# Sandwich of MoE, attention and MoE on one core: retimed half-slots, reordered first loads, and the causal mask of the first attention pass added on VectorE

**Profiler page.** The page is one execution under the profiler, slowest core; times in us unless marked ns, Lnnn a source line. Parts: engine busy times, 40 slices in busy tenths (PEclk is TensorE's granted clock), DMA queues, the critical chain, the costliest instruction groups (busy, mean ns, idle before and its releaser), DMA issues.

```text
span 1200.7 us, 22926 instructions
## 1 busy us (share of the span) xinstructions
PE 1161.9 (97%) x8321; PEld 701.3 (58%) x8321; DVE 817.4 (68%) x1577; ACT 577.9 (48%) x954; POOL 667.5 (56%) x737
## 2 busy tenths in 40 slices
PE   4899999998999999999999999999999999999998
PEld 2455555665556566566566665566665656656655
DVE  6888896668777777577677577677667555554444
ACT  3544544444554554654554555555555454333332
POOL 3545443367477577576676666666655545332232
PEclk9899999999999999999999999999999999999999
DMA  4311210000000000000000000000000000000000
GB/s 176 127 53 53 68 52 1 1 1 2 1 1 2 1 2 1 1 1 2 1 1 1 1 1 2 5 15 1 1 2 1 19 1 2 1 14 5 1 1 19
DMA packets 10108, 19.26 MB, mean 16 GB/s; under 512 B 2192, under 2 KB 6800, under 8 KB 10000
## 3 DMA queue, kind: packets, MB, share of 16 engines
q1 hardware_dynamic: 9136, 15.17, 3.8%
q10 hardware_dynamic: 864, 2.63, 0.6%
HBM read 15.70 MB, written 2.10 MB: 15 GB/s over the span
## 4 chain that ended last, share of the span: by engine, by line
PE 71%; DVE 5%; POOL 4%; issue 2%; ACT 1%; DVEq 0%; ACTq 0%; POOLq 0%
PE YB L302 21%; PE G L283 20%; PE U L283 20%; POOL RR L1125 2%; PE S L438 2%; PE S L464 1%; PE S L479 1%; PE S L370 1%; PE S L414 1%; PE S L416 1%; DVE TS L705 1%; PE S L410 1%; DVE TS L710 1%; POOL HS L1069 1%; DVE MXN L944 1%
## 5 line engine op out<-in xcount | busy, mean ns | idle before, releaser
L1069 POOL TENSOR_TENSOR HS<-TS,HS 128x512 f16<-128x512 f32 x256 | 300.1, 1172 | 411.1 <-ACT HS L538 409.8
L302 PE MATMUL YB<-W,HS 128*128 128x256 f16 x3036 | 374.6, 273 | 13.8 <-DVE X L726 12.8
L283 PE MATMUL G<-XS,W 128*128 128x512 f16 x1536 | 376.7, 381 | 0.6 <-ACT XS L568 0.4
L283 PE MATMUL U<-XS,W 128*128 128x512 f16 x1536 | 375.2, 380 | 0.0
L302 PEld LDWEIGHTS YB<-W,HS 128*128 128x128 f16 x3036 | 293.0, 98 | 90.3 <-DVE X L726 18.3
L705 DVE SCALAR_TENSOR_TENSOR TS<-TS,G 128x512 f32<-128x512 f32 x256 | 175.2, 684 | 227.7 <-ACT TS L531 227.5
L538 ACT ACTIVATE HS<-TS 128x512 f16<-128x512 f32 x256 | 161.1, 629 | 265.0 <-DVE TS L710 262.9
L531 ACT ACTIVATE TS<-G,TSC 128x512 f32<-128x512 f32 x256 | 175.5, 686 | 209.1 <-PE G L283 199.3
L283 PEld LDWEIGHTS U<-XS,W 128*128 128x128 f16 x1536 | 150.7, 98 | 183.1 <-issue 2.8
L283 PEld LDWEIGHTS G<-XS,W 128*128 128x128 f16 x1536 | 147.2, 98 | 133.3 <-issue 3.4
L710 DVE SCALAR_TENSOR_TENSOR TS<-TS,U 128x512 f32<-128x512 f32 x256 | 175.9, 687 | 28.8 <-DVE TS L705 1.4
(11 more groups left out here) (181 smaller groups left out, 877.8 us busy)
## 6 DMA issues: line engine op xcount, KB each, us to landing
room<-in_up SPq DMA_DIRECT2D x4, 512.0 KB, 3.2
out_y<-X SPq DMA_DIRECT2D x16, 128.0 KB, 1.7
X<-in_x SPq DMA_DIRECT2D x3, 512.0 KB, 5.6
room<-in_gate SPq DMA_DIRECT2D x3, 512.0 KB, 3.2
room<-in_down SPq DMA_DIRECT2D x3, 512.0 KB, 3.6
QKT<-in_gate SPq DMA_DIRECT2D x3, 512.0 KB, 3.6
QKT<-in_up SPq DMA_DIRECT2D x3, 512.0 KB, 3.3
QKT<-in_down SPq DMA_DIRECT2D x3, 512.0 KB, 4.1
```

The costliest lines, as they stand in the source:

```text
L283: mm = eng.matmul(bank[:, :], W[:, e, wl, jj, kk * I + m * P:kk * I + (m + 1) * P], flat(XS16[:, b % 2, xl, kk, :, :], 'cq'), start=q == 0 ...
L302: mm = eng.matmul(out, HS[:, j % 2, hl, kk, m * P:(m + 1) * P], W[:, e, wl, 2, kk * D:(kk + 1) * D], start=kk + hl + wl == 0, stop=kk == K ...
L1069: eng.tensor_tensor(HS[:, j % 2, 1, m, :], TS[:, k % 3, :], HS[:, j % 2, 0, m, :], ALU.subtract).then_inc(L['g_lo'].sem, 1)
```

**Starting point.**

| | before |
|---|---|
| median of 3 runs | 1202.97 us (1202.05 to 1203.33) |
| profiled execution | 1202.81 us, span 1200.7 us |
| TensorE busy | 1161.9 us (97%), 8321 matmuls |
| VectorE busy | 817.4 us (68%) |
| GpSimd busy | 667.5 us (56%) |
| ScalarE busy | 577.9 us (48%) |
| TensorE idle, 0 to 30 us | 16.9 us |
| TensorE idle, 30 to 60 us | 4.9 us |

**Task.**

```python
# x: (8, 256, 256) f32; layernorm without gain; D = 256
x = x + 0.5 * ffn(layernorm(x))      # ffn: 8 experts, all computed, weights by top-p 0.9 of softmax(x @ router_w.T)
x = x + attention(layernorm(x))
x = x + 0.5 * ffn(layernorm(x))      # the same ffn and weights

def ffn(x):                          # gate, up: (8, 512, 256); down: (8, 256, 512)
    for e in range(8):
        out += (silu(x @ gate_w[e].T) * (x @ up_w[e].T)) @ down_w[e].T * w[:, e:e+1]

def attention(x):                    # 16 heads and 4 key heads of 16 columns, causal over 256 positions
    q, k = rope(rms_norm(x @ Wq.T + bq)), rope(rms_norm(x @ Wk.T + bk))
    p = softmax(where(causal, q_gain * q @ k.T / 4, -inf))
    return (p @ v) @ Wo.T + bo
```

**Change tried.**

- The first pass's mask: `pe_max` no longer issues the two mask matmuls; `dve_max` adds MB and takes the maximum in one `tensor_tensor_reduce` for each head (128 columns for even tiles, 256 for odd ones), written back to the bank, where it had one `tensor_reduce` for a whole bank. MB holds a tile of zeros ahead of the mask. The copy of the maxima into the queries (`dve_mm`) moves one half-slot later.
- The half-slots of many pieces move by one to a few (preparation of experts 2, 7 and the q, k, v weights, the maxima, some layernorms, the routing, whose second part is split in two).
- The waits for the three shared banks are for those readers alone that read that bank.
- The first loads all go by SyncE's queue, gate weights of expert 0 ahead of the rest, up weights after the first four tiles of x have landed; experts 1 and 2 follow. The work ahead of half-slot 0 is reordered on each engine.
- LOW is bf16 and the router's remainder shares LG's memory.

```diff
-PREP = [-99, 0, 12, 24, 36, 47, 58, 69, 82]
+PREP = [-99, 0, 8, 24, 36, 47, 58, 72, 83]
...
-ATP = by_tile(108, 114, 16, 33)
+AT = {'at': (108, 114, 16, 33), 'qkv': (110, 116, 21, 39), 'qt': (117, 124, 30, 48), 'kt': (118, 125, 32, 48), 'q2': (125, 137, 48, 69)}
+MAX0 = (119, 122, 126, 128, 130, 132)
+MAXB = (37, 41, 50, 56, 59, 66)
+OUT = (5, 14)
+FTP0 = (3, 3, 6, 6)
+FIRST_FTP = (99, 102, 104, 109, 152, 152, 161, 161)
+FTP_LATER, ROUTE_LATER = (23, 24)
+ROUTE_FIRST = (0, 11, 112, 162)
+A_STEP = {'ax': 3, 'xl': 3, 'bo': 6}
+Q_STEP = {'rb1': 1, 'sq': 2, 'rb0': 2, 'rr': 3, 'r': 4, 'qn': 5, 'qz': 5, 'v': 5, 'qh': 6, 'ql': 7}
+I_STEP = {'eb': 1, 'ea': 1, 'ma': 2, 'ec': 3, 'hb': 2, 'mc': 3, 'ha': 3, 'lb': 3, 'hc': 4, 'la': 4, 'lc': 5, 'pv': 7, 'o': 8}
+R_STEP = {'r1': 1, 'ex': 1, 'r2': 1, 'r2b': 3, 'rank': 3, 'r3': 5}
+F_STEP = {'xn': 1, 'xh': 2, 'xl': 3}
+O_STEP = {'ot': 1, 'mm': 2, 'ad': 3}
+MM_STEP = 2
+W_FIRST = {'mx': 1, 'wt': 2, 'wr': 4, 'wb': 5, 'sc': 5, 'hi': 6, 'lo': 6}
+ATP, QKVP, QTP, KTP, QTP2 = (by_tile(c) for c in ('at', 'qkv', 'qt', 'kt', 'q2'))
 ATT = [s - 4 for s in ATP]
-QKVP = by_tile(110, 116, 21, BATCH + 3)
-QTP = by_tile(118, 124, 30, BATCH + 12)
-KTP = by_tile(118, 124, 32, BATCH + 12)
-QTP2 = by_tile(125, 136, BATCH + 12, BATCH + 33)
 MAXP, MAXS = ([], [])
 for t_ in range(NT):
-    a_ = FIRST + BATCH * (t_ // 2 - 1)
     MAXP += [(t_, j) for j in range(4 if t_ % 2 else 2)]
-    MAXS += [[120, 122], [126, 128, 130, 132]][t_] if t_ < 2 else [[a_ + 3, a_ + 5], [a_ + 14, a_ + 21, a_ + 23, a_ + 30]][t_ % 2]
+    part = slice(2, 6) if t_ % 2 else slice(0, 2)
+    MAXS += MAX0[part] if t_ < 2 else [FIRST + BATCH * (t_ // 2 - 2) + s for s in MAXB[part]]
 MAXN = [MAXP.index((t, 3 if t % 2 else 1)) for t in range(NT)]
-OUTP = [FIRST + BATCH * (t // 2 + 1) + (5, 14)[t % 2] for t in range(NT - 2)] + [ITEM[-1] + 9, ITEM[-1] + 13]
-FTP = [-99] * BT + [3 + c for c in range(BT)] + [98 + 3 * c for c in range(BT)] + [FIRST + 14, FIRST + 14, FIRST + 23, FIRST + 23]
-FTP += [FIRST + BATCH * (t // 2 + 1) + 23 for t in range(NT - 2)] + [OUTP[-1] + 8, OUTP[-1] + 8]
+OUTP = [FIRST + BATCH * (t // 2 + 1) + OUT[t % 2] for t in range(NT - 2)] + [ITEM[-1] + 9, ITEM[-1] + 13]
+FTP = [-99] * BT + list(FTP0) + list(FIRST_FTP)
+FTP += [FIRST + BATCH * (t // 2 + 1) + FTP_LATER for t in range(NT - 2)] + [OUTP[-1] + 8, OUTP[-1] + 8]
 TILE = [s - 4 - (f % 2 == 0 and f >= 3 * BT) for f, s in enumerate(FTP)]
-ROUTE = [3, 11, 112, FIRST + 25] + [FIRST + BATCH * (2 * b + 2) + 25 for b in range(NB - 1)] + [FTP[-1] + 2]
+ROUTE = list(ROUTE_FIRST) + [FIRST + BATCH * (2 * b + 2) + ROUTE_LATER for b in range(NB - 1)] + [FTP[-1] + 2]
...
-        MB = sb('MB', [P, P], F16)
-        LOW = sb('LOW', [P, E, E], F32)
+        MB = sb('MB', [P, 2, P], F16)
...
-            eng.wait_ge(*L['a_fc'].at(before(FTP[:3 * BT], s), 'xs'))
-            eng.wait_ge(*L['v_pv'].at(before(ITEM, s, 7), 'rd'))
+            f = max((f for f in range(3 * BT) if (f % 2 == 0 or f >= 2 * BT) and FTP[f] < s), default=-1)
+            eng.wait_ge(*L['a_fc'].at(f, 'xs'))
+            pv_read(eng, s, (0, 1))
...
+        def pv_read(eng, s, places):
+            i = max((i for i in range(NI) if i % 4 in places and ITEM[i] + I_STEP['pv'] < s), default=-1)
+            eng.wait_ge(*L['v_pv'].at(i, 'rd'))
...
                 for q in range(4):
                     kv = 2 * j + q // 2
                     for h, bank in ((0, S0), (1, S1)):
-                        eng.matmul(bank[:, q * P:(q + 1) * P], QT1[rows(h), 2 * kv + q % 2, :], keys[rows(h), 0, kv, :], start=q == 0, stop=False, skip_group_check=True, tile_position=(64 * h, 0))
-                for bank in (S0, S1):
-                    mm = eng.matmul(bank[:, :].rearrange('p (g k) -> p g k', g=G), ident16[:, :], MB[:, :].unsqueeze(1).broadcast_to([P, G, P]), start=False, stop=True, skip_group_check=True)
+                        mm = eng.matmul(bank[:, q * P:(q + 1) * P], QT1[rows(h), 2 * kv + q % 2, :], keys[rows(h), 0, kv, :], start=q == 0, stop=q == 3, skip_group_check=True, tile_position=(64 * h, 0))
+                        if q == 3:
+                            mm.then_inc(L['p_mx'].sem, 1)
...
+            for f in due(FTP[:2 * BT], s, 1):
+                act_fc(eng, f)
...
-            eng.wait_ge(*L['p_mx'].at(n, 'ab'))
+            eng.wait_ge(*L['p_mx'].at(n, 'b'))
             if j == 0:
                 eng.wait_ge(*L['v_mm'].at(t - 1, 'm2'))
+            if n == 0:
+                eng.wait_ge(s_i2, 2)
+            heads, width = (4, P) if t % 2 == 0 else (2, 2 * P)
+            mask = flat(MB[:, :, :], 'ak')[:, 2 * P - width:]
             for h, bank in ((0, S0), (1, S1)):
-                if t % 2 == 0:
-                    x, out = (bank[:, :].rearrange('p (a g k) -> p a g k', a=2, g=2), MXN[:, 2 * j:2 * j + 2, :, h])
-                else:
-                    x, out = (bank[:, :].rearrange('p (g k) -> p g k', g=2), MXN[:, j, :, h])
-                eng.tensor_reduce(out, x, AX.X, ALU.max, negate=True).then_inc(L['v_mp'].sem, 1)
+                for g in range(heads):
+                    out = MXN[:, 2 * j + g // 2, g % 2, h:h + 1] if t % 2 == 0 else MXN[:, j, g, h:h + 1]
+                    x = bank[:, g * width:(g + 1) * width]
+                    mx = eng.tensor_tensor_reduce(x, x, mask, -1.0, 3.0e38, ALU.add, ALU.min, out)
+                mx.then_inc(L['v_mp'].sem, 1)
...
+            for n in due(MAXS, s, MM_STEP):
                 if n in MAXN:
                     dve_mm(eng, MAXN.index(n))
...
-            eng.memset(MB[:, :], 0.0).then_inc(s_i1, 1)
+            eng.memset(MB[:, :, :], 0.0).then_inc(s_i1, 1)
             eng.wait_ge(s_i1, 8)
-            eng.affine_select(out=MB[:, :], in_=MB[:, :], compare_op=ALU.is_ge, fill=MASKED, base=0, pattern=[[-1, P]], channel_multiplier=1).then_inc(s_i2, 1)
+            eng.affine_select(out=MB[:, 1, :], in_=MB[:, 1, :], compare_op=ALU.is_ge, fill=MASKED, base=0, pattern=[[-1, P]], channel_multiplier=1).then_inc(s_i2, 1)
...
-            for i, (a, b) in enumerate(((0, 2), (2, 4), (4, 8))):
-                if i == 2:
-                    eng.dma_start(RAW[0][:, 1, :], d['up'][0]).then_inc(s_w[0][1], 16)
+            def x_load(i, a, b):
                 eng.dma_start(X[:, a:b, :], xt[:, a:b, :]).then_inc(s_x[i], 16)
-            for j in range(3):
-                sp_load(eng, j, 2)
+            x_load(0, 0, 2)
+            x_load(1, 2, 4)
+            sp_load(eng, 0, 0)
+            eng.wait_ge(s_x[1], 16)
+            sp_load(eng, 1, 0)
+            x_load(2, 4, 8)
+            sp_load(eng, 2, 0)
+            eng.dma_start(RW[:, :, :], d['rw']).then_inc(s_rw, 16)
+            for e in (1, 2):
+                for j in range(3):
+                    sp_load(eng, j, e)
+            for i in (3, 4):
+                x_load(i, (i - 1) * BT, i * BT)
             bc = lambda v: v.rearrange('(a n) -> a n', a=1).broadcast_to([P, v.shape[0]])
-            for i in (3, 4):
-                b = i - 1
-                eng.dma_start(X[:, b * BT:(b + 1) * BT, :], xt[:, b * BT:(b + 1) * BT, :]).then_inc(s_x[i], 16)
...
-            for e in range(2):
-                for j in range(3):
-                    if e or j != 1:
-                        eng.dma_start(RAW[e][:, j, :], d[('gate', 'up', 'down')[j]][e]).then_inc(s_w[e][j], 16)
-                if e == 0:
-                    eng.dma_start(RW[:, :, :], d['rw']).then_inc(s_rw, 16)
             for f in range(BT):
                 act_fx(eng, f)
-            for j in range(2):
-                act_fc(eng, 2 * j)
-                act_fc(eng, 2 * j + 1)
-                act_w(eng, 0, j)
+            act_fc(eng, 0)
+            act_w(eng, 0, 0)
+            for f in range(1, BT):
+                act_fc(eng, f)
+            act_w(eng, 0, 1)
...
-            for f in range(BT, BT + 2):
-                dve_f_stats(eng, f)
             dve_wr0(eng, 1)
             dve_scale0(eng, 1)
             dve_lo(eng, 0, 0)
-            for f in range(BT + 2, 2 * BT):
+            for f in range(BT, 2 * BT):
...
-            for f in range(2):
-                pe_ftp(eng, f, FTP[0])
             pe_wb0(eng, 0)
-            for f in range(2, BT):
+            for f in range(BT - 1):
                 pe_ftp(eng, f, FTP[0])
             pe_wt0(eng, 1)
+            pe_ftp(eng, BT - 1, FTP[0])
             pe_wb0(eng, 1)
```

More of the change, by code:

```diff
@@ L56, with by_tile @@
 ITEM = [FIRST + PER * i for i in range(NI)]
-def by_tile(first, second, even, odd):
+def by_tile(name):
+    first, second, even, odd = AT[name]
     slots = [first, second]
@@ L115, in sem, with flat @@
             return ctx.enter_context(nc.semaphore(name))
+        def flat(ap, dims):
+            return ap.rearrange(f"p {' '.join(dims)} -> p ({' '.join(dims)})")
         X = sb('X', [P, NT, D], F32)
@@ L151, in build @@
         RW = sb('RW', [P, KD, E], F32)
-        RWR = sb('RWR', [P, 2, KD, E], F32)
+        RWR = LG[:, :, :].rearrange('p (a k) e -> p a k e', a=2)
```

(133 more changed lines are left out.)

**Outcome.** The kernel now needs 2.5% less time.

| | before | after |
|---|---|---|
| median | 1202.51 us (1201.9 to 1203.33, 4 runs) | 1172.83 us (1172.39 to 1173.13, 4 runs) |
| ratio, 95% interval | | 0.9752 [0.9736, 0.9769] |
| span of the profiled execution | 1200.7 us | 1171.0 us |
| TensorE busy | 1161.9 us | 1145.8 us |
| VectorE busy | 817.4 us | 825.9 us |

The change takes off 29.7 us. In the spans, 16.1 us of that is less busy time of TensorE and 13.6 us less idle time (38.8 us before, 25.2 us after).

What follows compares the result with a forecast made beforehand. The prediction took TensorE to bound the kernel, busy for 1161.9 of 1200.7 us. Its terms summed as 1203 - 18 + 3 - 3 - 3.5 = 1181.5, stated as 1182 us, range 1173 to 1192 us.

Steps and rivals of the forecast that it cites:

- Direction: Whole kernel: faster, as TensorE bounds it; chances 0.93 faster, 0.02 the same, 0.05 slower.
- The mask's 96 matmuls taken off TensorE: Attention's first pass on TensorE: dropping the mask matmuls saves 18 us, taken between 15.7 and 22.2 us.
- VectorE's longer work: First pass's maxima on VectorE: 256 short operations replace 96 reductions, 34 us more work, mostly in idle time; charged 3 us.
- The strongest rival: VectorE's short operations cost 0.5 us and more, delay PSUM readings and eat the gain: 1208 us; chance of slower 0.05.
- The retimed half-slots: Moved pieces: give back about VectorE's 3 us charge, out of TensorE's 13.8 us of waits within the feed-forward work.
- The start: Before the first gate matmul: gate weights loaded first gain 2.5 us, reordered work 1 us, 3.5 us together.

**Why the prediction was right in direction and too small in size.**

The measured cause. The kernel gained 29.7 us by two things of about equal weight that depend on each other. The mask's matmuls are worth 13.3 us on TensorE: with them put back into the changed kernel it took 1186.1 instead of 1172.8 us. The other 16.4 us (1200.7 - 1184.3 us in the traces) come from the half-slots and loads, with the masks on TensorE as they were; undoing only two moves of VectorE's pieces cost 11.4 us of the gain. And the first needs the second: the kernel before with only the mask moved to VectorE, in the old half-slots, took 1200.5 us against 1203.1, 2.6 us instead of 13.3.

**Direction.** The forecast was faster, because TensorE is busy 97% of the span and sheds 96 matmuls. Right: 0.9752 [0.9736, 0.9769]. The time, 1172.8 us, lies 0.2 us below the range of 1173 to 1192 us.

**The mask's 96 matmuls taken off TensorE, forecast at 18 us: too much by 4.7 us.** I took a value between 15.7 us (busy time per matmul of the feed-forward rows) and 22.2 us (the busy time of the mask's own rows). Both are high. In steady work six matmuls of 512 columns follow the previous six by 1.29 to 1.31 us and twelve of 256 columns take as long (rows after the change):

```profile
379.95 1.47 PE L311 MATMUL G<-XS,W 128*128 128x512 f16 x6
...
381.26 1.46 PE L311 MATMUL U<-XS,W 128*128 128x512 f16 x6
...
382.55 1.47 PE L330 MATMUL YB<-W,HS 128*128 128x256 f16 x12
...
383.86 1.46 PE L311 MATMUL G<-XS,W 128*128 128x512 f16 x6
```

That is 0.215 us and 0.109 us each from start to start, and 32 x 0.215 + 64 x 0.109 = 13.9 us; putting them back cost 13.3. The Trainium skill, TensorE: Matmul & The Clock Gate, section Back-to-back issue gap, gives columns / 2.4 + 2.5 ns as the gap of a single isolated matmul, 0.216 and 0.109 us, and about 131 ns for one of 512 columns in a sustained stream of weight loads and matmuls. This stream, in which every matmul has its weight load, agrees with the first figure and not with the second. The price of a matmul in a full stream is its distance to the next start, not its row's busy time.

**VectorE's longer work, charged with 3 us: nothing in this kernel, about 11 us in the old half-slots.** I estimated 34 us more work; its line has 23.7 us more, and VectorE's whole busy time is 14.7 us longer with the mask than without it. With the retimed half-slots all of it is hidden: without any mask work on any engine the kernel took 1173.0 us, the same. The strongest rival that the prediction named, VectorE's bursts delaying the readings of PSUM until the gain is eaten, is what happened in kind when the mask moved alone: gaps of TensorE 7.4 us longer (1.1 us of them a later start), and three more stretches of 3.4 us at the lower of its two clock levels (granted clock 0.5, 1.2 instead of 2.4 GHz), about 5.1 us. In size it was too dark: it took 0.5 us and more for each operation, where they measured 0.38 us at 256 columns, and even there 2.6 us of the gain were left. Its 1208 us is also not the sum of its terms: 1203 - 18 - 3.5 and half of 66 us are 1214.5 us. So the rival described the old slots, and the slots were what the change had moved.

**The retimed half-slots, taken to give back 3 us: this step failed.** I took them as about the amount that VectorE's longer work costs, a net of zero. They gave 10.7 us behind the fourth unit alone (a unit is one expert on one block of 512 tokens, 64 in all), and 3.8 us of the start's gain hang on them too. TensorE's idle time ahead of the down matmuls, which wait until VectorE has read their PSUM bank YB, fell from 13.8 to 2.7 us, and between 300 and 1150 us every wait of TensorE (8.3 us) went; both also with the masks put back on TensorE. The timeline of the kernel before shows the pattern that did the harm:

```profile
402.01 1.28 DVE L944 TENSOR_REDUCE MXN<-S 128x2 f32<-128x512 f32 x2
...
403.39 0.95 DVE L952 CAST QS<-MXN 128x16 f16<-128x16 f32 x1
...
404.38 0.62 DVE L954 TENSOR_TENSOR QS<-MXN,QS 128x16 f16<-128x16 f32 x1
...
404.88 0.47 DVE L726 SCALAR_TENSOR_TENSOR X<-YB,WTC,X 128x256 f32<-128x256 f32 x1
405.27 0.67 DVE L705 SCALAR_TENSOR_TENSOR TS<-TS,G 128x512 f32<-128x512 f32 x1
405.41 1.49 PE L302 MATMUL YB<-W,HS 128*128 128x256 f16 x12 [1.88 <-DVE X L726]
```

VectorE works in order: two maxima, their copy and its remainder stand in one half-slot ahead of the reading of YB, and the one bank YB is what the next down matmuls need. VectorE came to this half-slot late already, as the half-slots ahead held the routing's comparisons (from 392.06 us) and its sums (until 400.70 us) beside their other work. The same place after the change, where no wait stands:

```profile
389.79 0.48 DVE L750 SCALAR_TENSOR_TENSOR X<-YB,WTC,X 128x256 f32<-128x256 f32 x1
390.19 0.63 DVE L983 CAST QS<-MXN 128x16 f16<-128x16 f32 x1
390.86 0.62 DVE L985 TENSOR_TENSOR QS<-MXN,QS 128x16 f16<-128x16 f32 x1
```

The change moves the copy one half-slot on, behind the reading, and takes the routing's second step apart: sum, reciprocal and product right behind the first step, the comparisons two half-slots later. Undoing these two moves in the changed kernel brought 5.4 us of waits back behind 300 us and cost 11.4 us in all (3.8 us of them at the start, where the first blocks are routed). Undoing only the copy's move brought 2.5 us of waits back and cost 3.7 us (3.0 us by the ratios to the kernel before timed beside each). I had the row with 12.8 us of waits for the reading of YB before me, and a diff that splits exactly what VectorE does ahead of it, but priced the moves without looking at which operations stood ahead of that reading.

**The start, forecast at 3.5 us (2.5 us from the gate weights loaded first, 1 us from the reordered work): 3.3 us at the first gate matmul, as forecast, but 5.6 us by the fourth unit.** Both parts held. VectorE reads the gate weights at 6.65 instead of 9.07 us, 2.4 us earlier, and from that reading to the first gate matmul it is 7.4 instead of 8.3 us, 0.9 us less. With the loads issued as before and the new order of work it read them at 10.27 us, the first gate matmul stood 7.4 us behind, at 17.69 us, and the kernel took 2.9 us more. What the forecast left out are 2.3 us in the next three units. Before, TensorE waited 3.3 us for the reading of YB until 58.82 us, and the granted clock was 0.5 for 3.4 us from 58.9 us on, which costs about half its length, 1.7 us; after, that wait is 1.5 us and the stretch isn't there. With the routing's second part in one piece again (and the copy of the maxima back, which doesn't run yet) the wait was 3.7 us, the stretch was back at 58.6 us, and only 1.8 of the 5.6 us were left. So 3.8 us of the start's gain also need the routing's split, and the loads and the split are not two sums to be added.

The other stretches at the lower clock: before, the granted clock was 0.5 for 6.8 us from 28.2 us on; after, for 3.4 us from 28.1 us on, and once more for 3.4 us at 267 us, behind a wait of 2.2 us. The Trainium skill, TensorE: Matmul & The Clock Gate, section What's actually happening, states the same two levels; the traces agree, as every stretch stands at 0.5 or 1.

How the 10.7 us behind the fourth unit come about (kernel with the masks back on TensorE against the kernel before): the gaps that the traces show fell by 10.5 us, 8.3 us behind 300 us and 2.2 us between 60 and 300 us. A wait costs more than its gap, as the matmuls on its two sides no longer overlap (a matmul of 256 columns takes 273 ns, and the next starts 109 ns behind it). Counted from start to start, against the usual distance of the same two shapes, the 13 waits behind 60 us cost 15.3 us for gaps of 13.2 us before, and the two that are left cost 3.1 us for 2.8. These 12.1 us, less 1.7 us for the stretch at half clock at 266 us, new in that stage, are 10.5 of the 10.7 us. The copy's 2.5 us of waits are 3.8 us by the same count, and the 5.4 us of both moves 6.7 us.

What stays open: the two moves account for 7.2 us behind the fourth unit, and the other 3.5 us are not put down to any of the remaining moved half-slots. Nor was it tried how much the narrower waits for the three shared banks bring by themselves, or how much comes from VectorE's other operations, some of which took half as long in the new half-slots (below).

The sum as it should have been: 13.3 for the matmuls, nothing for VectorE, 5.6 for the start with the routing's split, 10.7 for the retiming behind it, 29.6 us.

**What to carry to other kernels.**

Where one engine is full and another works through bursts in order, ask for each wait of the full engine which operations stand ahead of the one that releases it; moving two of VectorE's pieces was worth 11.4 us here, nearly as much as removing 96 matmuls from TensorE (13.3 us), and in the old half-slots removing these was worth only a fifth of that. Moving work off the bound engine onto a helper pays in full only if the helper's burst doesn't stand ahead of a reading that the bound engine needs. Price a matmul in a full stream by the distance from start to start, and read two changes made together by undoing each: here 2.6 us and 17 us alone, 29.7 us together.

**What the runs showed of the hardware that was not expected.**

- A short wait of TensorE is sometimes followed by a stretch at the lower clock. With the mask's move alone the granted clock fell to 0.51 at 585.4 us, behind a wait of 2.10 us that ended at 584.48 us; it stayed there for 3.4 us, which loses half of them. Behind a wait of 2.05 us that ended at 408.09 us it did not fall. In the changed kernel it fell at 267 us behind a wait of 2.24 us, and with the loads issued as before a wait of 2.02 us at the same place left it at 1. What decides was not tested.
- Adding a mask and taking the maximum in one operation costs VectorE about 40% more than the maximum alone, 85.4 us against 61.7 us for the same columns, although it is 256 operations instead of 96. Start to start, four operations of 256 columns in a row take 0.38 us each, with the read of the accumulator (0.14 us) overlapped. That such an operation is two instructions is also what the Trainium skill, VectorE: DVE Perf Modes, section Two Vector instructions with no wait between them, says; the trace agrees, with 256 of each.
- The same VectorE operation changed its duration with its place. The routing's comparison that writes GT, and the scaling of the queries and keys, before:

```profile
L866 DVE TENSOR_TENSOR GT<-PR 128x256 bf16<-128x256 f32 x8 | 9.1, 1138 | 0.0
L924 DVE TENSOR_TENSOR SQ<-RA,RR 128x320 f32<-128x320 f32 x16 | 20.9, 1306 | 6.0 <-POOL RR L1129 6.0
```

and after:

```profile
L893 DVE TENSOR_TENSOR GT<-PR 128x256 bf16<-128x256 f32 x8 | 3.4, 420 | 0.0
L951 DVE TENSOR_TENSOR SQ<-RA,RR 128x320 f32<-128x320 f32 x16 | 9.6, 598 | 0.0
```

The first took a mean of 1138 ns also with the mask's move alone, and 728 ns with the two moves undone. The one at 392.40 us of the kernel before took 1.38 us, with GpSimd at work from 392.23 us on; that GpSimd is the reason was not tested.
